# A fused attention, channel and expert kernel: stack A waits for the keys' transpose, stack B for the queries', and batch b+3 is normalised at the end of step b

### What is the reference?

```python
def _token_diffusion(x, Wqk, Wv, Wo, tau):          # x: 8 x 256 x 128, H = 16, dh = 8
    qk = (x @ Wqk).reshape(b, n, H, dh).transpose(0, 2, 1, 3)
    v = (x @ Wv).reshape(b, n, H, dh).transpose(0, 2, 1, 3)
    dot = jnp.einsum('bhnd,bhmd->bhnm', qk, qk)
    q2 = jnp.sum(qk * qk, axis=-1)
    logits = (2.0 * dot - q2[..., :, None] - q2[..., None, :]) / math.sqrt(dh)
    attn = jax.nn.softmax(logits * tau, axis=-1)
    out = jnp.einsum('bhnm,bhmd->bhnd', attn, v)
    return out.transpose(0, 2, 1, 3).reshape(b, n, d) @ Wo

y = layernorm(x)
y = y + token_diffusion(layernorm(y) * ln1_w + ln1_b) * gamma1
y = y + channel_diffusion(layernorm(y) * ln2_w + ln2_b) * gamma2
x = x + y
out = x + experts(layernorm(x))                      # 8 experts, each token goes to one
```

### What was edited?

On VectorE and on GpSimd the wait for the transpose of the queries moves from the front of the split to just ahead of the first write into `stackB`. The split of a batch is put in another order: the scaled queries `pf`, which need neither transpose, then all of `stackA`, then all of `stackB`. `normalise` moves from the front of a step to behind `pieces`, one batch further on, so that it stands ahead of `residual1` and not behind it; TensorE's `normT(n)`, which writes a bank that `residual1` reads, now waits for `residual1(n-4)` itself.

```diff
             def sum_pieces(n):
                 pool.wait_ge(s("sum_ready"), n + 1)
                 transposed(pool, "keys", n - 1)
-                transposed(pool, "qrys", n - 1)
                 link(copy(stackA[:, :, SUMCOL:SUMCOL + 1], cf[:, :].unsqueeze(2)))
...
                 pool.wait_ge(s("sums_ready"), n * 2 - 1)
+                transposed(pool, "qrys", n - 1)
                 copy(stackB[:, :, SUMCOL + 3:SUMCOL + 6], stackA[:, :, SUMCOL:SUMCOL + 3])\
                     .then_inc(s("sums_ready"), 1)
...
             def pieces(n):
                 dve.wait_ge(s("q_ready"), n + 1)
-                transposed(dve, "keys", n - 1)
-                transposed(dve, "qrys", n - 1)
-                a0 = link.mark(dve.tensor_copy(stackA[:, :, 0:8], q8))
                 b0 = link.mark(dve.tensor_tensor(pf[:, :, :].rearrange("p (t h) d -> p t (h d)", t=T), qs[:, :, :],
                                                  s2b[:, :, :].rearrange("p h d -> p (h d)").unsqueeze(1)
                                                  .broadcast_to([P, T, D]), ALU.mult))
+                transposed(dve, "keys", n - 1)
+                a0 = link.mark(dve.tensor_copy(stackA[:, :, 0:8], q8))
+                dve.wait_ge(s("sq_ready"), n + 1)
+                c = link.mark(dve.reduce_sum(c0[:, :], sq[:, :, :].rearrange("p t (h d) -> p (t h) d", d=DH), AX_X))
                 link.wait(a0)
                 a1 = link.mark(dve.tensor_tensor(ra[:, :, :], q8, stackA[:, :, 0:8], ALU.subtract))
-                link.wait(b0)
-                b1 = link.mark(dve.tensor_copy(stackB[:, :, 0:8], pf[:, :, :]))
-                dve.wait_ge(s("sq_ready"), n + 1)
-                c = link.mark(dve.reduce_sum(c0[:, :], sq[:, :, :].rearrange("p t (h d) -> p (t h) d", d=DH), AX_X))
-                link.wait(a1)
-                a2 = link.mark(dve.tensor_copy(stackA[:, :, 24:32], ra[:, :, :]))
                 link.wait(c)
                 dve.tensor_tensor(cf[:, :], c0[:, :], snegb[:, :, :].rearrange("p t h -> p (t h)"),
                                   ALU.mult).then_inc(s("sum_ready"), 1)
+                link.wait(a1)
+                a2 = link.mark(dve.tensor_copy(stackA[:, :, 24:32], ra[:, :, :]))
                 if n == 0:
                     dve.wait_ge(s("sum_ready"), 1)
                     first_sums()
-                b2_ = link.mark(dve.tensor_tensor(rb[:, :, :], pf[:, :, :], stackB[:, :, 0:8], ALU.subtract))
+                dve.tensor_copy(stackA[:, :, 8:24].rearrange("p k (r d) -> p k r d", d=8),
+                                stackA[:, :, 0:8].unsqueeze(2).broadcast_to([P, T * H, 2, 8]))
                 link.wait(a2)
                 dve.tensor_tensor(stackA[:, :, 40:48], ra[:, :, :], stackA[:, :, 24:32], ALU.subtract)
-
-                dve.tensor_copy(stackA[:, :, 8:24].rearrange("p k (r d) -> p k r d", d=8),
-                                stackA[:, :, 0:8].unsqueeze(2).broadcast_to([P, T * H, 2, 8]))
                 dve.tensor_copy(stackA[:, :, 32:40], stackA[:, :, 24:32]).then_inc(s("keys_ready"), 1)
+                transposed(dve, "qrys", n - 1)
+                link.wait(b0)
+                link(dve.tensor_copy(stackB[:, :, 0:8], pf[:, :, :]))
+                b2_ = link.mark(dve.tensor_tensor(rb[:, :, :], pf[:, :, :], stackB[:, :, 0:8], ALU.subtract))
+                dve.tensor_copy(stackB[:, :, 40:48], stackB[:, :, 0:8])
                 link.wait(b2_)
                 link(dve.tensor_copy(stackB[:, :, 8:16], rb[:, :, :]))
                 dve.tensor_tensor(stackB[:, :, 16:24], rb[:, :, :], stackB[:, :, 8:16], ALU.subtract)
-                dve.tensor_copy(stackB[:, :, 24:40], stackB[:, :, 0:16])
-                dve.tensor_copy(stackB[:, :, 40:48], stackB[:, :, 0:8]).then_inc(s("qrys_ready"), 1)
+                dve.tensor_copy(stackB[:, :, 24:40], stackB[:, :, 0:16]).then_inc(s("qrys_ready"), 1)
...
             def step(b, p):                      # VectorE
-                if b == 2:
-                    second_scale(2, 4 * T, TILES)
-                if has_second(b) and b > 0:
-                    normalise(b + 2)
...
                 if has_second(b):
                     pieces(b + 2)
+                if b == 1:
+                    second_scale(2, 4 * T, TILES)
+                if b + 3 < B:
+                    normalise(b + 3)
...
             def normT(n):                        # TensorE
                 pe.wait_ge(s("xn_ready"), n + 1)
+                ge(pe, s("x1_ready"), n - 3)
```

### What does the profiler show before the change?

The page is one execution under the profiler, slowest core; times in us unless marked ns, Lnnn a source line. Parts: engine busy times, 40 slices in busy tenths (PEclk is TensorE's granted clock), DMA queues, the critical chain, the costliest instruction groups (busy, mean ns, idle before and its releaser), DMA issues.

```text
span 223.5 us, 5324 instructions
## 1 busy us (share of the span) xinstructions
PE 182.7 (82%) x1749; PEld 135.5 (61%) x1749; DVE 130.8 (59%) x490; ACT 136.9 (61%) x237; POOL 103.0 (46%) x162
## 2 busy tenths in 40 slices
PE   0277746997979696989899997897996999999980
PEld 0146312443434343444569995787895999999980
DVE  4579918082837373686723679855900576677751
ACT  2115966488888786898975484813140577777740
POOL 6751604733333423392434614578840155554552
PEclk9999995699999998899999999999999799999997
DMA  4700090848576766659700000032773343333100
GB/s 97 188 0 1 5 193 16 165 123 154 131 144 142 133 151 124 158 111 221 241 0 4 0 0 3 24 120 72 226 135 85 104 109 103 97 109 92 41 8 0
DMA packets 45307, 21.40 MB, mean 96 GB/s; under 512 B 32076, under 2 KB 43343, under 8 KB 45280
## 3 DMA queue, kind: packets, MB, share of 16 engines
q1 hardware_dynamic: 42480, 17.23, 34.5%
q0 software_dynamic: 1504, 3.17, 4.7%
q10 hardware_dynamic: 1296, 0.67, 1.4%
HBM read 9.36 MB, written 4.81 MB: 63 GB/s over the span
## 4 chain that ended last, share of the span: by engine, by line
PE 41%; DVE 17%; DMA 15%; POOL 13%; SPq 6%; issue 5%; POOLq 1%; ACT 1%; DVEq 0%; ACTq 0%
DMA arena<-stackB 11%; PE psum L1531 10%; PE psum L1540 9%; SPq L362 5%; PE psum L1247 5%; POOL slots L519 5%; POOL stackA L453 4%; PE psum L1234 2%; DMA slots<-rec,pos 2%; PE psum L1455 2%; POOL rr L424 2%; DVE bn L823 1%; DMA xin<-in_x 1%; PE psum L1298 1%; PE psum L1323 1%
## 5 line engine op out<-in xcount | busy, mean ns | idle before, releaser
L602 ACT ACTIVATE arena<-psum 128x1024 f32<-128x1024 f32 x64 | 63.6, 1029 | 8.1 <-PE psum L1234 7.6
L579 POOL DMA_INDIRECT out<-arena x23 | 22.6, 983 | 32.6 <-DVE arena L1191 32.6
L1247 PE MATMUL psum<-arena,vaug 128*32 128x256 f32 x512 | 36.2, 402 | 0.2 <-ACT oT L618 0.2
L1234 PE MATMUL psum<-arena 64*128 64x256 bf16 x256 | 24.3, 286 | 5.5 <-issue 2.8
L1540 PE MATMUL psum<-w2s,hj 128*128 x184 | 25.1, 280 | 0.6 <-ACT hj L762 0.6
L1180 DVE TENSOR_TENSOR hpre<-psum,b1j 128x512 f32<-128x512 f32 x23 | 15.9, 692 | 16.2 <-PE psum L1531 16.1
L1531 PE MATMUL psum<-tTj,w1j 128*128 128x128 f32 x184 | 25.3, 282 | 0.0
L1540 PEld LDWEIGHTS psum<-w2s,hj 128*128 128x128 f32 x184 | 23.0, 197 | 0.8 <-issue 0.8
L1531 PEld LDWEIGHTS psum<-tTj,w1j 128*128 128x128 f32 x184 | 23.2, 198 | 0.0
L453 POOL TENSOR_TENSOR stackA<-cf,ones 128x32 bf16<-128x32 f32 x7 | 9.3, 1331 | 29.5 <-DVE cf L888 29.5
L762 ACT ACTIVATE hj<-hpre 128x512 f32<-128x512 f32 x23 | 14.5, 630 | 13.0 <-DVE hpre L1180 13.0
(11 more groups left out here) (208 smaller groups left out, 350.3 us busy)
## 6 DMA issues: line engine op xcount, KB each, us to landing
arena<-slots SPq DMA_DIRECT2D x23, 129.0 KB, 2.1
w1s<-in_w SPq DMA_DIRECT2D x8, 256.0 KB, 3.4
w2s<-in_w SPq DMA_DIRECT2D x8, 256.0 KB, 3.5
xin<-in_x SPq DMA_DIRECT2D x1, 768.0 KB, 8.0
slots<-padrec SPq DMA_DIRECT2D x5, 129.0 KB, 4.3
slots<-padrec ACTq DMA_DIRECT2D x4, 129.0 KB, 3.9
b2b<-in_b SPq DMA_DIRECT2D x1, 512.0 KB, 5.8
out<-arena POOLq DMA_INDIRECT x23
```

Of the source, the lines that this page charges most:

```text
L579: pool.indirect_dma_start(out_rows, bass.IndirectOffsetOnAxis(ap=recj[:, j, IDENT:].bitcast(I32), axis=0), oj[:, j, :], None, bounds_check ...
L602: act.activation(expo[j % 4][:, :, :, :].rearrange("p t e n -> p t (e n)"), lg_view(j % 2), ACT.Exp).then_inc(s("exp_ready"), 1)
L1234: i = pe.matmul(logit_banks[j % 2][e][:, t * N:t * N + N], keysT[p][rows, t, j, :], qrysT[p][rows, :, j, :], start=True, stop=True)
L1247: i = pe.matmul(pv_bank[32 * jj:32 * jj + 32, half * N:half * N + N], vaug[p][:, t, 4 * g + jj, :], expo[(2 * g + jj // 2) % 4][:, jj % 2, ...
```

### How fast was the old version?

| | before |
|---|---|
| median of 3 runs | 223.26 us (222.84 to 224.73) |
| profiled execution, own time | 225.28 us |
| its span | 223.5 us |
| TensorE busy | 182.7 us (82%) |
| ScalarE busy | 136.9 us (61%) |
| VectorE busy | 130.8 us (59%) |
| GpSimd busy | 103.0 us (46%) |

### What did the forecast say?

The prediction took the single stacks' ring, waiting for the queries' transpose, to set the pace at 11.46 us a step; about 1 us less in five or six steps gave 223.3 - 5.3 = 218.0 us, range 214.5 to 221.5.

### Did it help?

Change in run time: -3.8%.

The kernel after takes 215.56 us (median of 4 runs, 215.49 to 215.74), the kernel before 224.0 us beside it (4 runs, 222.84 to 224.81): a ratio of 0.9621, with a 95% interval of 0.9564 to 0.9677. The ratios leave disturbed executions out, but the traces of the two kernels with filling matmuls, at the end of the experiments, are of such executions (225.64 and 223.02 us), so only what happens in which order is read from them.

A forecast was written before the change was run, and what follows sets the result against it.

The forecast's parts named there:

- the stage: Mid-loop steps in which a stack is made, forecast to give the gain, about 1 us in each of five or six.
- the later step: A mid-loop step in which a stack is made, forecast at 10.5 us instead of 11.46.
- the ring of stacks: Mid-loop chain: split, GpSimd's columns, keys' transpose, queries' transpose, next split; 11.46 us round, the queries' landing to drop out.
- the split of the wait frees a later step: Mid-loop, stack A can start at 67.6 us instead of 68.94, 1.3 us earlier; the query wait then costs nothing.
- the time from the split to the keys' transpose: In the mid-loop step, split starting at 57.48 us, keys' transpose issued at 62.03 and landing at 66.4.
- TensorE's 10.24 and ScalarE's 10.00 us of work: Next limits per step, feeding each other through two logit banks without packing perfectly, capping the step at 10.5 us.
- TensorE's wait of 1.24 us for the normalised batch: Mid-loop wait on TensorE, forecast to vanish because normalising ahead of the residual brings its input forward.
- the sum: About 1 us in five or six steps, 5 to 6 us in all: 223.3 - 5.3 = 218.0 us.
- The way to slower: VectorE's query wait holds up normalisation, TensorE and next projection about 0.5 us in five steps: 226 us; slower by over 1%, 0.04.

The follow-up runs named there:

- the two kernels with filling matmuls: The new order with both waits in front, plus 28 or 15 unread identity matmuls on TensorE in step 1: 224.19 us (28), 221.83 us (15).

### Why was the prediction right, and where it was wrong?

The kernel took 215.56 us where 218.0 was forecast: the direction, the stage and the later step were right, the size and part of the reasons were not.

**The main cause.** The single pair of stacks set the pace: each batch's split waited for the queries' transpose of the batch before, 9.5 us in five waits. The change takes this wait out in two ways at once. The keys' stack no longer waits for the queries, and the new order of VectorE's instructions has the keys' stack ready sooner. Either one alone shortens a later step from 11.27 us to 10.60 (two instructions moved) or 10.34 (the wait split), as against 10.47 with both. Only both together shorten the first two rounds, from the first to the third transpose of a normalised batch, by more than 1.4 us: they took 27.86 us before, 26.90 and 26.49 with one of them, and 22.92 with both. With both waits in front, whatever the order, stack A waits in the first round for the queries (5.5 us before, 3.3 to 3.8 in a new order); in the old order a write into stack B stands ahead of the product that GpSimd needs for stack A, so the split of the wait stops half way. That is why one alone takes 219.57 or 218.79 us, some 4 us under the kernel before, and both 215.5, some 8 under it.

**Right: the ring of stacks, and a step of 10.5 us.** A later step was forecast at 10.5 us and measured 10.47; stack A follows the division, as was said, and the queries' landing then costs nothing: VectorE waits for a DMA once, 0.9 us, and for the keys.

**Right, but not the only way: that the split of the wait frees a later step.** With the wait split and the old order kept, a step took 10.34 us. But with both waits back in front and only the new order kept, it took 10.47 us too. The prediction took the time from the split to the keys' transpose as given. With the new order GpSimd's first column copy shrank from 1.33 us to 0.35, and the product it waits for came sooner, so that the queries land before VectorE gets to stack A even with the wait in front.

**Wrong: what bounds the step next.** The prediction named TensorE's 10.24 and ScalarE's 10.00 us of work and said that TensorE's wait of 1.24 us for the normalised batch would vanish. It fell to 0.82 us. Nor is 10.24 us TensorE's work of one step: it was read in a stretch that held 122 matmuls, some of them of the next step. From one transpose of a normalised batch to the next TensorE's 112 or 113 matmuls are busy for 9.66 us in the kernel before (62.95 to 74.41 us) and 9.62 after, and with only the wait split two steps took 10.07 us. By the trace the step is now bound by one loop: on TensorE from the transpose of the normalised batch to that of the outputs, 3.74 us without a pause (57.83 to 61.57), then on VectorE, also without a pause, division, split, normalisation and residual, 6.59 us (to 68.16), then TensorE's next transpose of a normalised batch, 0.82 us late. The split lies in this loop, and the new order made it longer, 4.28 us from start to end against 3.87 before. Moving the normalisation ahead of the residual brought nothing, since TensorE now has to wait for the residual behind it; put back, the kernel took 215.54 us.

**Mis-sized: the sum.** It counted 1 us in five or six steps alike, 5.3 us. Measured between the two profiles, the three later steps gave 2.4 us, 0.8 each, but the first two rounds 4.9. Before, in the first round VectorE stood idle for 5.5 us until the queries landed; in the kernel after it waited 0.9 us, for the keys. That round gave 3.0 us, and the wait accounts for it and not the clock: with both waits in front and only two of VectorE's instructions moved it still took 14.37 us, at a granted clock of 1.00, against 14.97 before and 11.99 after. The second round gave 1.96 us, of which 1.65 are TensorE's own: its 112 matmuls were busy for 11.30 us before, with a granted clock of 0.50 to 0.64 from 36 to 44 us, and for 9.65 us at 1.00 after. Behind the sixth transpose of a normalised batch the clock differed too: the same 195 matmuls took 18.36 us at 0.91 before and 17.01 at 1.00 after, in one execution each, and the one before was 1.3 us above its median, so this part cannot be put down to the change alone. The sum had neither the first rounds by themselves nor the clock; that it came as near as 2.4 us is in part luck, as it took the later steps for more than they gave and the first rounds for less.

**The way to slower** that the prediction named, VectorE held up by the queries ahead of the normalisation, did not occur: no wait of VectorE for the queries is left in the profile after.

**Left open:** what a full clock alone would give in the second round. With both waits in front and TensorE kept busy by 15 added matmuls, whose results nobody reads, the clock stayed at 1.00 in the second round of an execution of 223.02 us, but there VectorE waited 1.48 us for the queries, and TensorE's clock fell one step later. The same kernel also took 218.96 and 220.64 us, no less than the 219.09 us without the added matmuls; what happened in those executions is not shown.

### What carries over to other kernels?

When two buffers are handed round a ring, look for the instruction of the second buffer's work that stands ahead of the first buffer's last one: a split wait helps fully only if the order lets the first buffer be finished without the second. Removing a wait in steady state can be had in more than one way, so test each part alone, and look at the first rounds by themselves: a mean step hides them, and here they gave 4.9 of the 9.8 us between the two profiles. Ask of each part what it costs the engine that bounds the step: the new order got GpSimd done sooner, but made VectorE's split 0.4 us longer. An instruction moved ahead of another gains nothing where the consumer then waits for the one behind.

### What did the runs show of the hardware?

A small GpSimd instruction (128 x 32 elements) took 1.33 us when it was released beside a row of VectorE instructions without a wait between them, and 0.35 us when two of VectorE's instructions were moved. In the slow case, VectorE's timeline in the kernel before beside GpSimd's copy from 59.35 to 60.68 us:

```profile
59.19 0.41 DVE L893 TENSOR_TENSOR rb<-pf,stackB 128x256 f32<-128x256 f32 x1
59.52 0.41 DVE L895 TENSOR_TENSOR stackA<-ra,stackA 128x256 bf16<-128x256 f32 x1
59.86 0.28 DVE L897 COPY stackA<-stackA 128x512 bf16<-128x512 bf16 x1
60.06 0.21 DVE L899 COPY stackA<-stackA 128x256 bf16<-128x256 bf16 x1
60.20 0.28 DVE L901 CAST stackB<-rb 128x256 bf16<-128x256 f32 x1
60.51 0.43 DVE L902 TENSOR_TENSOR stackB<-rb,stackB 128x256 bf16<-128x256 f32 x1
```

The copy ended 0.2 us after L901, the first of these instructions behind which VectorE waits for its own result. In the fast case VectorE paid: in the kernel after, its copy of 128 x 512 beside GpSimd took 0.43 us in the mean and not 0.285, and the split as a whole grew by about 0.4 us. What lets GpSimd in is not shown, and the order alone does not decide it: with only the wait split, VectorE's instructions stood in the old order, and GpSimd's copy started 0.16 us behind the start of the same subtraction `rb` at 57.07 and at 67.61 us, yet took 1.33 us the first time and 0.46 the second. The second time it ended at 68.07 us, ahead of L901 at 68.62. The Trainium skill, page "SBUF — State Buffer", section "Who interferes with whom", says that a VectorE instruction with two SBUF inputs contends with a GpSimd instruction that reads SBUF, and of VectorE in its two-port modes that "Whoever issues first gets the shared pair for the whole instruction; the other fully blocks". The longer copy, which starts behind a subtraction with two SBUF inputs, is in line with that; but its delay of 1.0 us is longer than any one of VectorE's instructions beside it (0.21 to 0.43 us), so here it lasted over several in a row.

TensorE's granted clock fell to half, 1.2 of 2.4 GHz, around the long idle times of the first rounds: with an idle time of 2.83 us that ended at 34.15 us in the kernel before (0.50 from 36 to 40 us), and with one of 3.12 us that ended at 38.22 with both waits in front (0.50 from 40 to 44 us). In the kernel after, where TensorE idled for at most 1.26 us ahead of an instruction there, it stayed at 1.00 from 32 to 100 us. The length of a single idle time does not tell it alone: in the kernel before the clock stayed at 1.00 behind 1.78 us that ended at 74.41 us, and fell to 0.50 by 88 us behind 1.74 us that ended at 85.83; and in the kernel after it was at 0.50 from 26 to 28 us, where the idle time ahead, until 24.11 us, was 1.05 us.
